# First-layer weight blocks kept in SBUF and added by VectorE, in a seven-product fused MLP

**Profiler page.** How to read it: one execution, slowest core, us unless ns; L and a number is a source line. 1 busy time by engine, 2 the same in 40 slices (tenths; PEclk the granted TensorE clock), 3 DMA queues, 4 the chain that set the end, 5 groups by cost and what they waited for, 6 DMA issues and landing times.

```text
span 527.1 us, 5948 instructions
## 1 busy us (share of the span) xinstructions
PE 493.9 (94%) x2124; PEld 403.5 (77%) x2124; DVE 361.6 (69%) x371; ACT 223.4 (42%) x265; POOL 101.2 (19%) x139
## 2 busy tenths in 40 slices
PE   5648699999999999999999999999999999999985
PEld 2536588888788888888888888888888888888864
DVE  2943678866678945657578778766778789886743
ACT  1212454664645664444534446342232364434330
POOL 1278430011200035597152000000000000000000
PEclk9688799999999999999999999999999999999998
DMA  7999965999750679998499231962423396232503
GB/s 162 216 222 218 202 140 139 207 231 220 123 130 31 170 157 228 168 147 129 97 219 239 84 102 61 193 165 81 117 84 100 101 198 161 80 108 92 139 22 81
DMA packets 76846, 75.94 MB, mean 144 GB/s; under 512 B 11232, under 2 KB 50192, under 8 KB 76816
## 3 DMA queue, kind: packets, MB, share of 16 engines
q1 hardware_dynamic: 65824, 58.21, 46.4%
q0 software_dynamic: 10240, 16.81, 19.2%
q10 hardware_dynamic: 752, 0.53, 0.4%
HBM read 73.43 MB, written 2.10 MB: 143 GB/s over the span
## 4 chain that ended last, share of the span: by engine, by line
PE 84%; DMA 5%; SPq 4%; POOL 2%; DVE 2%; issue 1%; ACT 1%; ACTq 0%
PE acc L907 84%; DMA w_raw<-in_L_rec_Wn 4%; SPq L269 2%; SPq L246 1%; DMA tiles<-in_L_rec_Wn 1%; POOL bias_rows L413 1%; POOL tiles L400 1%; DVE w_lo L656 1%; DVE x_lo L664 1%; ACT w_hi L515 0%; SPq L120 0%; DVE w_lo L659 0%; ACT w_hi L517 0%; DVE tiles L881 0%; DVE tiles L885 0%
## 5 line engine op out<-in xcount | busy, mean ns | idle before, releaser
L907 PE MATMUL acc<-x_hi,w_hi 128*128 128x512 f32 x704 | 277.0, 396 | 25.8 <-DVE x_lo L664 16.5
L907 PE MATMUL acc<-x_lo,w_hi 128*128 128x512 f32 x704 | 275.8, 392 | 0.0
L907 PE MATMUL acc<-x_hi,w_lo 128*128 128x512 f32 x704 | 275.7, 392 | 0.0
L907 PEld LDWEIGHTS acc<-x_hi,w_hi 128*128 128x128 f32 x704 | 134.3, 191 | 56.3 <-issue 28.2
L907 PEld LDWEIGHTS acc<-x_lo,w_hi 128*128 128x128 f32 x704 | 133.7, 190 | 27.8
L907 PEld LDWEIGHTS acc<-x_hi,w_lo 128*128 128x128 f32 x704 | 133.3, 189 | 28.2
L517 ACT CAST w_hi<-w_raw 128x1024 fp32r<-128x1024 f32 x45 | 47.2, 1048 | 148.3 <-PE acc L907 123.8
L659 DVE TENSOR_TENSOR w_lo<-w_raw,w_hi 128x1024 fp32r<-128x1024 f32 x45 | 54.9, 1221 | 78.9 <-ACT w_hi L517 78.9
L664 DVE TENSOR_TENSOR x_lo<-tiles,x_hi 128x1024 fp32r<-128x1024 f32 x68 | 82.8, 1218 | 0.0
L523 ACT CAST x_hi<-tiles 128x1024 fp32r<-128x1024 f32 (+1 forms) x68 | 71.3, 1048 | 10.7 <-DVE tiles L621 10.0
L515 ACT CAST w_hi<-w_raw 128x512 fp32r<-128x512 f32 x48 | 27.4, 619 | 67.8 <-PE acc L907 63.8
(11 more groups left out here) (66 smaller groups left out, 185.2 us busy)
## 6 DMA issues: line engine op xcount, KB each, us to landing
tiles<-in_r_field_vectors SPq DMA_DIRECT2D x48, 256.0 KB, 7.6
w_raw<-in_L_rec_Wo SPq DMA_DIRECT2D x64, 128.0 KB, 2.6
w_raw<-in_L_rec_Wa SPq DMA_DIRECT2D x60, 128.0 KB, 3.3
landing<-in_r_field_vectors SPq DMA_DIRECT2D x24, 256.0 KB, 6.4
w_raw<-in_L_rec_Wa POOLq DMA_DIRECT2D x48, 128.0 KB, 7.7
w_raw<-in_L_rec_Wa SPq DMA_DIRECT2D x8, 512.0 KB, 3.7
w_raw<-in_L_rec_Wo SPq DMA_DIRECT2D x8, 512.0 KB, 3.7
w_raw<-in_L_rec_Wn SPq DMA_DIRECT2D x6, 512.0 KB, 5.7
```

Source lines behind the costliest of these rows:

```text
L907: return nc.tensor.matmul(banks[:, b, :], w[:, b * P:(b + 1) * P], x_tile, start=start, stop=stop, skip_group_check=True)
```

**Old kernel.**

| | us |
|---|---|
| median of 3 runs | 529.87 |
| the profiled execution's own time | 528.93 |
| its span | 527.1 |
| PE busy | 493.9 (94%) |
| DVE busy | 361.6 (69%) |
| ACT busy | 223.4 (42%) |
| POOL busy | 101.2 (19%) |

**Task.**

```python
x_not = jnp.take(fv, not_idx, axis=1)                       # fv is (512, 8, 1024) f32, 2 fields
t = jnp.tanh(relu(x_not @ Wn1 + bn1) @ Wn2 + bn2)           # Wn1, Wn2: 1024 x 1024
iv = fv.at[:, not_idx, :].set(t)
def pair_fuse(pairs, W1, b1, W2, b2):                       # W1: 2048 x 1024, W2: 1024 x 1024
    v = jnp.concatenate([jnp.take(iv, pairs[:, 0], axis=1), jnp.take(iv, pairs[:, 1], axis=1)], -1)
    return relu(v @ W1 + b1) @ W2 + b2
and_out = pair_fuse(and_pairs, Wa1, ba1, Wa2, ba2)          # 2 pairs
or_out = pair_fuse(or_pairs, Wo1, bo1, Wo2, bo2)            # 1 pair
y = (and_out.sum(1) + or_out.sum(1) + sum of the fields of iv in no pair) / (pairs + such fields)
```

**Modification.** The four 512 x 512 blocks of the first layer's weights are each loaded once, into slots of their own (13 slots instead of 7, the new ones in tiles that other fields use later). VectorE adds the blocks (`add_weights`) in place of the GpSimd transfers; layers 1 and 2 keep those. ScalarE's queue issues the three index transfers ahead of its weight load. The warm-up has 11 matmuls instead of 6. Of the last two pairs only the very last is done bank by bank. VectorE's work in the first layer has a new order, and two of the four turns of the first rest field come two pairs later.

```diff
-WARM_UP = 6
+WARM_UP = 11
-SLOTS = 7
+SLOTS = 13
...
-    for layer in range(2):
-        for step, last in ((0, 0), (1, 3), (4, 4), (5, 5), (6, 6)):
-            for p in range(PER_STEP[layer]):
-                fill((layer, step, p), NOT_RING[n % len(NOT_RING)], 1 if layer else NQ, pair_of(layer, last, p))
+    for m, k, first_slot, last in ((0, 0, 0, 4), (1, 0, 5, 4), (1, 1, 7, 6), (0, 1, 11, 5)):
+        for p in range(PER_STEP[0]):
+            fill((0, (m, k), p), first_slot + p, NQ, pair_of(0, last, p))
...
# SyncE
         load_half(sp, negated[0], 0, not_land[0], not_landed[0])
-        load_weights(0, 0, 1)
+        load_block(0, 0, 1)
         load_half(sp, negated[1], 0, not_land[2], not_landed[2])
-        load_weights(0, 1, 0)
+        for p in range(2):
+            load_block(1, 0, p)
+            load_block(1, 1, p)
         load_half(sp, negated[1], 1, not_land[3], not_landed[3])
-        load_weights(0, 1, 1)
-        load_weights(0, 4, 0)
+        for p in range(2):
+            load_block(0, 1, p)
         load_half(sp, negated[0], 1, not_land[1], not_landed[1])
-        load_weights(0, 4, 1)
-        load_weights(0, 5, 0)
         sp.wait_ge(order_ready, 3)
         fields = registers.load(field_at[0:1, 2:SPARE + 1], SPARE - 1)
         field_half(2, 0)
         field_half(2, 1)
-        load_weights(0, 5, 1)
-        load_weights(0, 6, 0)
-        load_weights(0, 6, 1)
         load_weights(1, 0, 0)
         field_half(3, 0)
...
# GpSimd
-        add_block(0, 1, 0)
-        add_block(0, 1, 1)
...
-        for layer in range(3):
+        for layer in (1, 2):
...
# ScalarE
-        load_spread(act, wn1, 0, 0, half_cols(0), FILLS[0, 0, 0])
         for first, src in ((0, not_idx), ...):
             act.dma_start(idx_i[:, first:first + n], src.to_broadcast([P, n])).then_inc(idx_landed, DMA)
+        load_spread(act, wn1, 0, 0, half_cols(0), FILLS[0, (0, 0), 0])
...
# VectorE
+        def add_weights(step, p):
+            a00, a10, a11, a01 = (FILLS[0, block, p] for block in ((0, 0), (1, 0), (1, 1), (0, 1)))
+            sums = raws[SUM_SLOT + p]
+            if step in (1, 2, 3):
+                more = {1: a11, 2: a00, 3: a01}[step]
+                dve.wait_ge(w_landed[more.slot], more.landed)
+                if step == 1:
+                    dve.wait_ge(w_landed[a10.slot], a10.landed)
+                    ins = nc.vector.tensor_tensor(sums, raws[a10.slot], raws[more.slot], ALU.add)
+                else:
+                    dve.wait_ge(w_lo_ready, pair_of(0, step - 1, p) + 1)
+                    ins = nc.vector.tensor_tensor(sums, sums, raws[more.slot], ALU.add)
+            else:
+                dve.wait_ge(w_added, 1 + p)
+                ins = nc.vector.tensor_tensor(raws[a10.slot], raws[a10.slot], raws[a00.slot], ALU.add)
+            ins.then_inc(w_added, 1)
...
-        TURNS = ({6: 1, 7: 1, 8: 1, 10: 1},
+        TURNS = ({8: 1, 10: 2, 12: 1},
...
-        NEGATED = {0: ((2, 0), (2, 1)), 1: ((3, 0),), 2: ((3, 1),), 3: ((1, 0),), 4: ((1, 1),)}
+        def first_layer_work(j):
+            if j == 1:
+                turn_negated(2, 0)
+                add_columns(0, 1, 0)
+                add_weights(1, 0)
+                turn_negated(2, 1)
+            elif j == 2:
+                add_columns(0, 1, 1)
+                add_weights(1, 1)
+                add_weights(2, 0)
+            elif j == 3:
+                add_weights(2, 1)
+                turn_negated(3, 0)
+                add_columns(0, 2, 0)
+            elif j == 4:
+                turn_negated(3, 1)
+                add_columns(0, 2, 1)
+                add_weights(3, 0)
+            elif j == 5:
+                add_weights(3, 1)
+                turn_negated(1, 0)
+            elif j == 6:
+                turn_negated(1, 1)
+                add_weights(4, 0)
+            elif j == 7:
+                add_columns(0, 4, 0)
+                add_weights(4, 1)
+            elif j == 8:
+                add_columns(0, 4, 1)
+            elif j in (11, 12):
+                add_columns(0, 6, j - 11)
...
# TensorE
-        for n in range(OUT0, PAIRS - 2):
+        for n in range(OUT0, PAIRS - 1):
...
+        hi_waits(PAIRS - 1)
+        lo_waits(PAIRS - 1)
         for b in range(HB):
-            for n in (PAIRS - 2, PAIRS - 1):
-                if b == 0:
-                    hi_waits(n)
-                    lo_waits(n)
-                for u in range(2):
-                    last = triple(n, u, b, psum[0], False, n == PAIRS - 1 and u == 1)
+            for u in range(2):
+                last = triple(PAIRS - 1, u, b, psum[0], False, u == 1)
```

More of the change, by code:

```diff
@@ L72, in fill @@
         before[slot] = last_pair + 1
-    n = 0
-    for layer in range(2):
-        for step, last in ((0, 0), (1, 3), (4, 4), (5, 5), (6, 6)):
-            for p in range(PER_STEP[layer]):
-                fill((layer, step, p), NOT_RING[n % len(NOT_RING)], 1 if layer else NQ, pair_of(layer, last, p))
-                n += 1
+    for m, k, first_slot, last in ((0, 0, 0, 4), (1, 0, 5, 4), (1, 1, 7, 6), (0, 1, 11, 5)):
+        for p in range(PER_STEP[0]):
+            fill((0, (m, k), p), first_slot + p, NQ, pair_of(0, last, p))
+    n = 2
+    for step, last in ((0, 0), (1, 3), (4, 4), (5, 5), (6, 6)):
+        for p in range(PER_STEP[1]):
+            fill((1, step, p), NOT_RING[n % len(NOT_RING)], 1, pair_of(1, last, p))
+            n += 1
     slots = {0: (2, 0, 1, 3), 1: (4, 2, 0, 1), 4: (3, 2, 0, 1), 5: (3, 2, 0, 1), 6: (3, 2, 0, 1)}
@@ L177, in build @@
     raws = ([wraw[:, 2 * s:2 * s + 2, :] for s in range(3)] + [hid[:, 12:14, :], hid[:, 14:16, :]]
-            + [last_field[:, 0:2, :], last_field[:, 2:4, :]])
+            + [last_field[:, 2 * s:2 * s + 2, :] for s in range(4)]
+            + [xt[:, 6 * BLK + 2 * s:6 * BLK + 2 * s + 2, :] for s in range(4)])
+    SUM_SLOT = 9
     t3_and = hid[:, 14:16, :]
@@ L213, in build @@
     tanh_loaded = sem("tanh_loaded")
+    w_added = sem("first_weight_sums_added")
     act_read = sem("act_read_banks")
@@ L265, in build, with raw_of @@
     WEIGHTS = (wn1, wn2, wa1)
+    def raw_of(layer, step, p):
+        if layer == 0:
+            if step in (1, 2, 3):
+                return raws[SUM_SLOT + p]
+            block = {0: (0, 0), 4: (1, 0), 5: (0, 1), 6: (1, 1)}[step]
+            return raws[FILLS[0, block, p].slot]
+        return raws[FILLS[layer, {2: 1, 3: 1}.get(step, step), p].slot]
     def load_spread(eng, w, row0, k, cols, fill):
@@ L276, in raw_free, with load_block @@
                 sp.wait_ge(w_lo_ready, fill.before)
+        def load_block(m, k, p):
+            load_spread(sp, wn1, *block_rows(0, k, p), half_cols(m), FILLS[0, (m, k), p])
         def load_weights(layer, step, p):
@@ L414, in _ @@
                                ).then_inc(small_landed, DMA)
-        for layer in range(3):
+        for layer in (1, 2):
             per = PER_STEP[layer]
-            if layer > 0:
-                for p in range(per):
-                    add_block(layer, 1, p)
+            for p in range(per):
+                add_block(layer, 1, p)
             add_block(layer, 4, 0)
@@ L503, in _, with w_ready, w_landed_for, w_hi @@
         nc.scalar.activation(first_tanh[:, :], land[:, 0, 0:1], ACT.Tanh).then_inc(tanh_loaded, 1)
-        def w_hi(n, fill, summed, is_spread):
-            if summed:
-                act.wait_ge(w_summed[fill.slot], summed)
-            else:
-                act.wait_ge(w_landed[fill.slot], fill.landed)
+        def w_ready(layer, step, p):
+            if layer == 0 and step in (1, 2, 3, 4):
+                act.wait_ge(w_added, 2 * (step - 1) + p + 1)
+            elif layer == 0:
+                fill = FILLS[0, {0: (0, 0), 5: (0, 1), 6: (1, 1)}[step], p]
+                act.wait_ge(w_landed[fill.slot], fill.landed)
+            else:
+                fill = FILLS[layer, {2: 1, 3: 1}.get(step, step), p]
+                if step in (1, 2, 3, 4):
+                    act.wait_ge(w_summed[fill.slot], SUMS[layer, step, p])
+                else:
+                    act.wait_ge(w_landed[fill.slot], fill.landed)
+        def w_landed_for(n):
+            act.wait_ge(w_landed[FILLS[n].slot], FILLS[n].landed)
+        def w_hi(n, raw, is_spread):
             if n >= 2:
                 act.wait_ge(pairs_done, n - 1)
-            raw, to = raws[fill.slot], whi[:, ring(n), :]
+            to = whi[:, ring(n), :]
             if is_spread:
@@ L563, in _ @@
                     n = pair_of(layer, step, p)
-                    fill_step = {2: 1, 3: 1}.get(step, step)
-                    w_hi(n, FILLS[layer, fill_step, p], SUMS.get((layer, step, p)), layer == 1)
+                    w_ready(layer, step, p)
+                    w_hi(n, raw_of(layer, step, p), layer == 1)
                     x_ready(layer, step, p)
@@ L587, in _ @@
             q, half = divmod(n - OR0, 2)
-            w_hi(n, FILLS[n], None, False)
+            w_landed_for(n)
```

(36 more changed lines are left out.)

**Effect.** New time over old: 0.9577, so faster.

The changed kernel took 508.16 us (median of 4 runs, 507.25 to 508.94) against 530.34 us for the kernel before (4 runs, 529.3 to 532.34): a ratio of 0.9577, 95% interval 0.9543 to 0.961.

The account below looks back on a forecast made before the run. TensorE was taken to bound the kernel once it runs. First layer with clock 18.5 us and tail 2.2 make 20.7, less 2 for new waits: 529.9 - 18.7 = 511 us, range 506 to 517.

Parts of the forecast that it names:

- The first layer: First to third product: the third starts at about 40 us instead of 57.25; 17 us gained, 18.5 with half-clock matmuls.
- The start: Before the first product: indices sent first let it begin near 13 us, about 4.5 us earlier; 2 us fewer half-clock matmuls.
- That the first product runs at the full clock: First product's matmuls: after the longer warm-up they run at full clock, about 2 us of half-clock matmuls fewer.
- The tail: Last pairs: the 2.48 us wait before the last pair goes, the banks' finish gives a little back; 2.2 us gained.
- Two us for new waits: Taken off the gain: 2 us for short waits of VectorE's longer list (eight adds) and the second layer's loads.
- The strongest way to lose: Later turns make the load queue deliver second-layer weights late, four steps at six us each: 535 us; slower had chance 0.02.

**Why the prediction was right, and where a step was off.**

The main cause is the first layer's weights. In the kernel before, a sum of two weight blocks came from a transfer that adds in place. For the third and fourth product it could be issued only when the step before had split its weights, and its data could be used 12 to 13 us later (the one for the third product was issued at 40.88 us and split from 53.67 us), while VectorE adds the same tile in 1.23 us. The change's weights alone, with the old start and the old tail, took 512.45 us against 531.06 us: 18.6 us (interval 15.7 to 22.1) of the 22.2 us by which the whole change lowered the median. It was not the bytes: with all the old traffic put back beside the change, 75.94 MB as before, the kernel took 511.75 us, 3.6 us above the change. It was not the order of GpSimd's list either: with the transfer for the third product issued 3.4 us earlier, the kernel before became only 2.9 us faster. With just two of the four steps added by transfers again (516.54 us), some 7 us of the gain were lost, by the ratios to the kernel before.

The forecast was 511 us for 508.16 measured. Point by point:

- **The first layer, forecast 17 us and 18.5 with the clock: right.** The third product was forecast at about 40 us and started at 40.69 instead of 57.25. Another 2.3 us (1.5 forecast) followed up to the second layer, where the granted clock had been 0.80 from 50 to 60 us and is now 1.00; 0.4 us of it is a shorter wait for the second layer's weights. On the way, the loads were usable at 24.2 us where 22 were forecast, the second product came at 29.03 and not 27.5, and it waited 1.53 us, not 3, because TensorE came to it later too.
- **The start, forecast 4.5 us earlier plus 2 us of clock: mis-sized.** It came 3.0 us earlier. The indices landed early, as forecast (the ordering began at 5.08 us, before 9.52), but the first product started at 14.76 us and not near 13. Its columns now were the late part: VectorE stood idle for 1.35 us until the first half field could be turned at 12.29 us. That load was issued at 4.83 us where it had been 3.15, because SyncE's two reads of the indices took 3.51 us (1.14 and 2.37) where they had taken 1.84 (0.85 and 0.99). They read beside the transfers that now go first.
- **That the first product runs at the full clock: wrong.** Its first eight matmuls took 3.49 us, against 3.75 before and 2.06 at the full clock with the start alone changed. TensorE had been idle for 2.00 us behind the longer warm-up, and the granted clock of 10 to 20 us is 0.83. From its first matmul to its last the first product took 0.4 us less than before, not 2.
- **How much of the start counts:** alone on the kernel before it moved the third product by 0.2 us, since the next weights were late; beside the weights it was worth 1.5 us in the second layer. The sum was right not to add the start on its own: it took the third product's time from the loads, which the start moved little (the first weight add began at 25.19 us with the old start and at 24.18 with the new), and the error of the start so stayed out of the total.
- **The tail, forecast 2.2 us: right by the trace** (a wait of 2.48 us gone, 0.1 us given back). With the new tail alone on the kernel before the medians say 4.3 us, with an interval of 2.5 to 6.0; what lies beyond 2.5 is open.
- **Two us for new waits, of VectorE's longer list and of the second layer's loads: about right in size, in part by luck.** The list cost less than 0.2 us each at the third and fourth product, and the second layer's wait grew shorter. The longest new wait, 1.20 us, stands in the third layer behind an adding transfer, which the forecast had not named. VectorE was busy 9.0 us longer (370.6 us against 361.6), and from 24 to 52 us it is its list that TensorE follows.
- **The strongest way to lose did not happen.** The load queue did stand behind the later turns: from 60 to 70 us it moved 2 GB/s. But the second layer's weights were still in time; the wait there is 0.47 us, before 0.84.

The Trainium skill, "VectorE: DVE Perf Modes", section "The TRN2 errata — SBUF-src ops pay a fixed extra latency per instruction", gives an fp32 add of two tensors (N + 151) / 0.96 ns. By that an estimate for 1024 elements is 1224 ns; the trace has 1.22 to 1.23 us, and agrees.

The medians differ by 22.2 us and the two profiled executions by 20.2 us of span. The stretches of the two traces add up to the span. The other 2 us lie in which executions were profiled: the one of the kernel before took 528.93 us, 1.4 below its median, and the one of the change 508.94 us, 0.8 above its own.

**What to carry to other kernels.**

A transfer that adds in place looks free in the profile, since no engine computes, but it has a latency: from its issue to the first use, mostly 9 to 14 us here for 512 KB while the queues were full. If it may start only after the last use of what it adds to, that latency stands in series with the consumer at every step. Read it as the time from the issuing row to the row that waits for the data, and compare it with loading the parts ahead and adding them on an engine with room, 1.2 us here. And before counting an earlier start as a gain, look at what the next product waits for: 2.9 us at the start were worth 0.2 us while that was late, and 1.5 us once it was not.

**What the hardware showed that was not expected.**

- TensorE's clock after the longer warm-up: behind an idle time of 1.58 us the granted clock was 1.00 (2.4 GHz) and eight matmuls took 2.06 us. Behind idle times of 2.00, 2.06 and 2.88 us eight matmuls took 3.49, 3.65 and 3.75 us, at a granted clock of 0.50 to 0.54 over that time (nearly all of it at 1.2 GHz). In the changed kernel the clock was still 1.00 at 15.0 us, when the matmuls had begun, and 0.50 from 15.5 us on. So 0.4 us more idle time went with eight matmuls that took 1.4 us longer. This is one trace each, and the warm-up with the short idle time also ended 0.5 us or more later than the others, so that the idle time decided it is not shown.
- With three small transfers put first on one queue, another queue's reads were slower: SyncE's two reads of the indices took 1.84 us with a weight load ahead on ScalarE's queue, and 3.5 us with the index transfers ahead (0.87 and 2.63 with the start alone changed; 1.14 and 2.37 in the full change). The field load behind them was issued at 3.15 to 3.18 us in the four kernels with the old start and at 4.79 to 4.85 us in the four with the new one. Why the second read waits so is not known from these runs.
